# Gated cross-attention and block-sparse feed-forward: ReLU and the marks of the maxima kept in PSUM, new orders on all engines, fewer matmuls of a constant

**Profile.** One profiled execution on the slowest core, in us unless ns is written; L12 is line 12 of the kernel. 1 busy time (PEld: TensorE's weight loads), 2 busy tenths in 40 slices (PEclk: granted clock), 3 DMA queues, 4 the chain that ended last, 5 costly groups with the idle time before them and its releaser, 6 DMA issues.

```text
span 283.0 us, 3910 instructions
## 1 busy us (share of the span) xinstructions
PE 237.8 (84%) x1408; PEld 202.9 (72%) x1408; DVE 187.3 (66%) x305; ACT 119.5 (42%) x336; POOL 121.1 (43%) x133
## 2 busy tenths in 40 slices
PE   7778454969696765996899999995999999999995
PEld 3545254948585564885688988893888888988883
DVE  4988753537798775196479777563897765767532
ACT  3963265833919144326442644362445412212220
POOL 5873258086366476500752443106462321214050
PEclk9999996899899799899799999997999999999999
DMA  6999400010001000101100100120100100310102
GB/s 209 411 408 405 152 19 19 2 20 19 0 5 34 9 0 10 21 19 74 21 20 0 39 10 9 22 93 19 21 0 19 30 10 19 95 37 20 30 9 74
DMA packets 20931, 17.19 MB, mean 61 GB/s; under 512 B 16176, under 2 KB 16816, under 8 KB 20912
## 3 DMA queue, kind: packets, MB, share of 16 engines
q1 hardware_dynamic: 20480, 16.69, 18.6%
q10 hardware_dynamic: 432, 0.26, 0.3%
HBM read 11.17 MB, written 2.10 MB: 47 GB/s over the span
## 4 chain that ended last, share of the span: by engine, by line
PE 48%; DVE 24%; POOL 11%; ACT 8%; issue 4%; DMA 3%; DVEq 0%; ACTq 0%; POOLq 0%
PE ffn L337 8%; PE ffn L338 7%; PE ffn L339 7%; PE HT L337 5%; PE HT L338 5%; PE HT L339 5%; POOL w_lo L485 4%; DVE first L941 3%; POOL probs L463 2%; ACT probs L644 2%; DVE blk_max L929 2%; DVE h L954 2%; DVE is_max L931 2%; PE att L1137 2%; PE att L337 2%
## 5 line engine op out<-in xcount | busy, mean ns | idle before, releaser
L337 PE MATMUL HT<-xfT,w1T_hi 128*128 128x256 f32 x224 | 64.3, 287 | 0.0
L338 PE MATMUL HT<-xfT,w1T_hi 128*128 128x256 f32 x224 | 63.8, 285 | 0.0
L339 PE MATMUL HT<-xfT,w1T_lo 128*128 128x256 f32 x224 | 63.7, 284 | 0.0
L491 POOL TENSOR_TENSOR hT_lo<-h,hT_hi 128x512 fp32r<-128x512 f32 x28 | 37.8, 1353 | 56.3 <-ACT hT_hi L676 56.3
L337 PE MATMUL ffn<-w_hi,hT_hi 128*128 128x512 f32 x112 | 47.2, 421 | 8.5 <-POOL w_lo L485 8.1
L338 PE MATMUL ffn<-w_lo,hT_hi 128*128 128x512 f32 x112 | 46.0, 410 | 0.0
L339 PE MATMUL ffn<-w_hi,hT_lo 128*128 128x512 f32 x112 | 45.6, 407 | 0.0
L337 PEld LDWEIGHTS HT<-xfT,w1T_hi 128*128 128x128 f32 x224 | 43.3, 193 | 0.6
L338 PEld LDWEIGHTS HT<-xfT,w1T_hi 128*128 128x128 f32 x224 | 43.3, 193 | 0.4
L339 PEld LDWEIGHTS HT<-xfT,w1T_lo 128*128 128x128 f32 x224 | 43.2, 193 | 0.0
L941 DVE TENSOR_TENSOR_SCAN first<-doubling,is_max 128x512 bf16<-128x512 bf16 (+1 forms) x32 | 42.4, 1323 | 0.6
(11 more groups left out here) (179 smaller groups left out, 418.5 us busy)
## 6 DMA issues: line engine op xcount, KB each, us to landing
w_raw<-in_w1T SPq DMA_DIRECT2D x7, 512.0 KB, 8.5
w_raw<-in_w SPq DMA_DIRECT2D x7, 512.0 KB, 15.3
out<-rows SPq DMA_DIRECT2D x7, 256.0 KB, 2.3
rows<-in_x SPq DMA_DIRECT2D x1, 1024.0 KB, 18.5
c_raw<-in_c2T SPq DMA_DIRECT2D x1, 640.0 KB, 9.5
rows<-in_x SPq DMA_DIRECT2D x2, 256.0 KB, 3.8
rows<-in_x SPq DMA_DIRECT2D x1, 512.0 KB, 10.3
firstT<-first SPq DMA_TRANSPOSE x32, 2.4
```

The source lines that it names most:

```text
L337: nc.tensor.matmul(ps, lhs_hi, rhs_hi, start=start, stop=False)
L338: nc.tensor.matmul(ps, lhs_hi, rhs_lo, start=False, stop=False)
L339: return nc.tensor.matmul(ps, lhs_lo, rhs_hi, start=False, stop=stop)
L491: nc.gpsimd.tensor_tensor(hT_lo[:, m % 2, :], h[:, m % 2, :], hT_hi[:, m % 2, :].bitcast(f32), ALU.subtract).then_inc(hT_lo_ready, 1)
```

**Starting point.**

| | before |
|---|---|
| median of three runs, us | 284.65 (284.33 to 285.06) |
| profiled execution: own time, us | 284.8 |
| profiled execution: span, us | 283.0 |
| TensorE matmuls busy | 237.8 us, 84% |
| VectorE busy | 187.3 us, 66% |
| ScalarE busy | 119.5 us, 42% |
| GpSimd busy | 121.1 us, 43% |
| granted clock of TensorE, mean | 0.958 |
| matmuls of the constant (`doubling`) | 36, median 379 ns |
| HBM read, written | 11.17 MB, 2.10 MB |

**Task.**

```python
def xattn(up, down):                      # per batch: 64 x 512 and 64 x 128
    q = einsum('oc,bcn->bon', Wq, up)
    k = einsum('oc,bcm->bom', Wk, down)
    v = einsum('oc,bcm->bom', Wv, down)
    attention = softmax(einsum('bcn,bcm->bnm', q, k) / 8)
    return einsum('oc,bcn->bon', Wskip, up) + einsum('bnm,bcm->bcn', attention, v)

def ffn(x):                               # 1024 rows of 512; w1, w2t: 1792 x 512
    inter = x @ c1_w.T @ c2_w.T           # rank 16
    idx = argmax(inter in blocks of 32)   # 56 blocks, the first maximum
    h = relu(einsum('bkm,bm->bk', w1[idx], x))
    return einsum('bk,bkm->bm', h, w2t[idx])

x = x + tanh(g_xattn) * xattn(layernorm(x), ctx)
x = x + tanh(g_ffn) * ffn(layernorm(x))
```

**Modification.** ReLU writes back into the PSUM bank of HT, and the mask reads it there; so the wait for the buffer `h` moves from ReLU to the mask, and HT waits for the mask of two steps back. The marks of the maxima overwrite the low-rank product in its PSUM bank, the scan reads them there, and the bank's next writer waits for the scan. `neg_max`, `row_sum` and `inv_sum` have two buffers. The normalisations of tiles 0 and 1 and the low part of c1 move from VectorE to GpSimd. Tile 1's A and v are computed as three passes into one half of the bank. Of the matmuls of a constant the first six calls stay and thirty go. The order of the calls on all engines is rewritten, for pair 0 fully by hand.

```diff
             def relu(p, s):
                 m = step(p, s)
                 act.wait_ge(HT_done, m + 1)
-                if m >= 2:
-                    act.wait_ge(hT_lo_ready, m - 1)
-                nc.scalar.activation(h[:, m % 2, :], HT_ps[m % 2][:], ACT.Relu).then_inc(relu_ready, 1)
+                nc.scalar.activation(HT_ps[m % 2][:], HT_ps[m % 2][:], ACT.Relu).then_inc(relu_ready, 1)
...
-                nc.vector.tensor_tensor(is_max[:, 0:w].rearrange("p (b i) -> p b i", i=BLK), blocks,
-                                        blk_max[:, 0:w // BLK].unsqueeze(2).to_broadcast([P, w // BLK, BLK]),
+                nc.vector.tensor_tensor(blocks, blocks, blk_max[:, 0:w // BLK].unsqueeze(2).to_broadcast([P, w // BLK, BLK]),
                                         ALU.is_equal).then_inc(is_max_ready, 1)
...
-                nc.vector.tensor_tensor_scan(first[:, n % FIRSTS, 0:w], doubling[:, 0:w], is_max[:, 0:w], 0.0,
+                nc.vector.tensor_tensor_scan(first[:, n % FIRSTS, 0:w], doubling[:, 0:w], in_ps[n % 2][:, 0:w], 0.0,
                                              ALU.mult, ALU.add).then_inc(first_ready, 1)
...
                 dve.wait_ge(relu_ready, m + 1)
-                nc.vector.scalar_tensor_tensor(h[:, m % 2, :], flat(firstT[:, 2 * s:2 * s + 2, :]), 1.0, h[:, m % 2, :],
+                if m >= 2:
+                    dve.wait_ge(hT_lo_ready, m - 1)
+                nc.vector.scalar_tensor_tensor(h[:, m % 2, :], flat(firstT[:, 2 * s:2 * s + 2, :]), 1.0, HT_ps[m % 2][:],
                                                ALU.is_equal, ALU.mult).then_inc(h_ready, 1)
...
             def inter(t, g):
...
                 if c >= 2:
-                    pe.wait_ge(is_max_ready, c - 1)
+                    pe.wait_ge(first_ready, c - 1)
...
             def HT(p, s):
...
                 if m >= 2:
-                    pe.wait_ge(relu_ready, m - 1)
+                    pe.wait_ge(h_ready, m - 1)
...
             def turn_probs(t, half):
                 if t == 0:
                     pe.wait_ge(ident_ready, 1)
-                    pe.wait_ge(dve_probs_ready, half + 1)
-                elif t == 1 and half == 1:
-                    pe.wait_ge(dve_probs_ready, 3)
-                else:
-                    pe.wait_ge(probs_ready, 1 if t == 1 else (t - 2) * 2 + half + 2)
+                pe.wait_ge(probs_ready, t * 2 + half + 1)
```

On VectorE the first stage changes as follows (further down its calls are permuted too):

```diff
             row_max(0, 0)
             row_max(0, 1)
             AV_low(1)
             inv_sums(0, 0)
-            normalise(0, 0)
             row_max(1, 0)
             inv_sums(0, 1)
-            normalise(0, 1)
             row_max(1, 1)
+            PT_low(0, 0)
+            PT_low(0, 1)
             inv_sums(1, 0)
-            PT_low(0, 0)
             inv_sums(1, 1)
-            normalise(1, 1)
-            PT_low(0, 1)
-            dve.wait_ge(c1_hi_ready, 1)
-            nc.vector.tensor_tensor(c1T_parts[:, :, :, 1, :], ...
```

More of the change, by code:

```diff
@@ L494, in _ @@
+            identity()
+            WT_low()
             x_rstd_step(0)
-            WT_low()
+            x_rstd_step(1)
             ctx_low(1)
[L497 to L501, removed]
+            w1_high(2)
@@ L514, in _ @@
+            c2_low(0)
             rstd2_step(1)
+            mean1(2)
+            ctx_low(2)
             w1_low(5)
-            ctx_low(2)
-            mean1(2)
             w1_low(6)
             rstd1_step(2)
-            up_low(2)
             c2_low(1)
             w1_low(7)
+            mean1(3)
+            up_low(2)
+            ctx_low(3)
             w2_low(0)
+            normalise(2, 0)
             w2_low(1)
-            for p in range(NP):
+            normalise(2, 1)
+            w2_low(2)
@@ new lines, in _ @@
+            c2_low(2)
+            rstd1_step(3)
+            hT_low(0, 0)
+            w2_low(3)
+            rstd2_step(2)
+            hT_low(0, 1)
+            w2_low(4)
+            w2_low(5)
+            w2_low(6)
+            up_low(3)
+            hT_low(0, 2)
+            hT_low(0, 3)
+            normalise(3, 0)
+            normalise(3, 1)
+            w2_low(7)
+            w2_low(8)
+            c2_low(3)
+            ctx_low(4)
+            hT_low(0, 4)
+            mean1(4)
+            w2_low(9)
@@ L527, in _ @@
+            rstd1_step(4)
+            w2_low(10)
+            w2_low(11)
+            hT_low(0, 5)
+            rstd2_step(3)
+            up_low(4)
+            w2_low(12)
+            w2_low(13)
+            hT_low(0, 6)
+            for p in range(1, NP):
                 a, b = 2 * p + 2, 2 * p + 3
-                ahead = p < NP - 1
-                if ahead:
+                if p < NP - 1:
                     normalise(a, 0)
+                hT_low(p, 0)
+                if p < NP - 1:
@@ L544, in _ @@
+                if p < NP - 1:
                     up_low(b)
[L545 to L550, removed]
+                if a + 2 < TILES:
+                    rstd1_step(a + 2)
+                if p < NP - 1:
+                    normalise(b, 0)
                 hT_low(p, 3)
-                if ahead:
-                    normalise(b, 0)
+                if p < NP - 1:
@@ L720, in _ @@
-            c2_high(0)
+            ctx_high(2)
+            w1_high(4)
+            w1_high(5)
             PT_high(1, 0)
             PT_high(1, 1)
[L723 to L727, removed]
+            c2_high(0)
+            c1_high()
             w1_high(6)
-            xfT_high(1)
-            t_high(1)
-            ctx_high(2)
             w1_high(7)
             mean(2)
+            xfT_high(0)
@@ L734, in _ @@
+            t_high(0)
+            xfT_high(1)
+            ctx_high(3)
             c2_high(1)
+            t_high(1)
             centre(2)
             norm1(2)
+            mean(3)
+            AV_high(2)
             up_high(2)
+            w2_high(0)
+            c2_high(2)
             relu(0, 0)
-            AV_high(2)
-            w2_high(0)
             w2_high(1)
+            w2_high(2)
+            hT_high(0, 0)
             exps(2, 0)
+            centre(3)
             exps(2, 1)
-            for p in range(NP):
+            w1_high(8)
@@ new lines, in _ @@
+            PT_high(2, 0)
+            PT_high(2, 1)
+            relu(0, 1)
+            w2_high(3)
+            relu(0, 2)
+            w1_high(9)
+            w1_high(10)
+            hT_high(0, 1)
+            AV_high(3)
+            relu(0, 3)
+            norm1(3)
+            w2_high(4)
+            w1_high(11)
+            up_high(3)
+            w2_high(5)
+            hT_high(0, 2)
+            w2_high(6)
+            w1_high(12)
+            xfT_high(2)
+            hT_high(0, 3)
+            exps(3, 0)
@@ new lines, in _ @@
+            t_high(2)
+            c2_high(3)
+            exps(3, 1)
+            relu(0, 4)
+            w2_high(7)
+            w1_high(13)
+            ctx_high(4)
+            w2_high(8)
+            PT_high(3, 0)
+            w2_high(9)
+            PT_high(3, 1)
+            w2_high(10)
+            hT_high(0, 4)
+            relu(0, 5)
+            mean(4)
+            w2_high(11)
+            centre(4)
+            hT_high(0, 5)
+            relu(0, 6)
+            norm1(4)
+            AV_high(4)
@@ L746, in _ @@
+            w2_high(12)
+            xfT_high(3)
+            hT_high(0, 6)
+            up_high(4)
+            w2_high(13)
+            t_high(3)
+            exps(4, 0)
+            relu(1, 0)
+            exps(4, 1)
+            for p in range(1, NP):
                 a, b = 2 * p + 2, 2 * p + 3
-                ahead = p < NP - 1
+                hT_high(p, 0)
                 relu(p, 1)
-                hT_high(p, 0)
-                if ahead:
-                    ctx_high(b)
+                if p < NP - 1:
@@ L782, in _ @@
-                relu(p, 4)
[L783 to L791, removed]
+                if a + 2 < TILES:
+                    mean(a + 2)
+                hT_high(p, 2)
+                relu(p, 3)
+                if p < NP - 1:
+                    xfT_high(a)
+                    AV_high(b)
+                    up_high(b)
@@ L792, in _ @@
+                if a + 2 < TILES:
+                    centre(a + 2)
+                    norm1(a + 2)
+                if p < NP - 1:
+                    exps(b, 0)
+                hT_high(p, 3)
+                if p < NP - 1:
+                    exps(b, 1)
+                    t_high(a)
+                relu(p, 4)
                 relu(p, 5)
-                if ahead:
+                if p < NP - 1:
                     PT_high(b, 0)
@@ L856, in AV_low @@
                 A_rest(t)
+                if t == 1:
+                    v_rest(t).then_inc(AV_lo_ready, 1)
+                    return
                 v_rest(t).then_inc(AV_rest_ready, 1)
-                dve.wait_ge(AV_rest_ready, t)
+                dve.wait_ge(AV_rest_ready, t - 1)
                 for b in range(PAIR):
@@ L1006, in _ @@
             t_low(0)
+            xfT_low(1)
             find_max(0, 0)
```

(157 more changed lines are left out.)

320 lines of the change are left out of this document (150 added, 170 removed).

**Forecast.** Bounds: a VectorE and ScalarE chain before 40 us, TensorE with waits to 135 us, then TensorE's pace. Terms -1 + 3 - 7 + 1 = -4 took 284.65 to 280.6 us, range 273 to 287 us.

**Outcome.** Change in run time: -14.3%.

The kernel after takes 243.85 us (median of four runs, 242.86 to 244.97) against 284.5 us for the kernel before beside it: ratio 0.857, 95% interval 0.853 to 0.861. In the profiled executions the span fell from 283.0 to 241.0 us, 42.0 us.

What follows compares the result with a forecast made beforehand.

Steps and rivals of the forecast that it cites:

- a quarter of TensorE's 25.8 idle us: Pair 0: new orders bring the third tile's attention, low parts and v forward, returning about a quarter of idle time, -7 us.
- Later pairs: From 135 us: TensorE, busy 139.95 of 148 us, sets the pace; new waits, mostly hidden behind other matmuls, add 1 us.
- The new waits: After pair 0: HT waits for the mask two steps back, the next low-rank product for the scan; mostly hidden, +1 us.
- The forms, for which nothing was booked: Masks' input and marks in PSUM may shorten the 1477 ns scan; VectorE is off the path while TensorE is full.
- -1 us for VectorE: First stage: three normalisations leave VectorE, 3.8 us; GpSimd's pieces still in line cost 2.1 us, handing over 0.7 us.
- +3 us for the clock: First stage: with thirty of 36 constant matmuls gone, TensorE runs at 1.2 GHz for part of its length; an estimate.
- The reasoning from idle time: Between 40 and 135 us, a quarter idle, clock averaged 0.91; a first stage with more idle time should show lower.
- slow end: First stage mostly at low clock, +5 us; pair 0's HTs wait for marks and mask, orders return only 2 us: 287 us.

**Why the prediction missed the size.**

The prediction was 280.6 us with a range of 273 to 287 us; the kernel took 243.85 us. The side was right, the size was not: a gain of 4 us was forecast and one of 41 us measured.

**The main cause.** The rewritten orders carry most of the gain. Every engine works its calls in the written order, and in the old one two reciprocals of the row sums, which GpSimd and TensorE needed, stood behind two masks and the maximum, marks and scan of a group. With ReLU and the marks alone put back into SBUF, and all new orders kept, the kernel after took 254.38 us, 30.1 us under the kernel before. With pair 0's orders alone put back it took 266.49 us, 22.6 us more than the kernel after; with those of pairs 1 to 3 alone put back 252.76 us, 8.9 us more. The forms put back cost 10.5 us, and the thirty constant matmuls put back gave 241.43 us, 2.4 us less. These four differences come to 39.6 of the 40.65 us, but they are not shares of it, since the forms gave 4.4 us in the old orders and 10.5 us in the new. In the other direction, the forms and the earlier reciprocals together brought the kernel before to 260.09 us; pairs 1 and 2 then lasted 53.0 and 53.3 us, as after the whole change, and what was still missing lay in pair 0, 71.2 us against 54.5.

**Pair 0: the prediction let the orders return a quarter of TensorE's 25.8 idle us between 40 and 135 us, -7 us; the stage gained 27.3 us.** This is the step that failed most. TensorE's idle time in pair 0 went from 23.1 to 2.6 us, nearly all of it, and its busy time from 58.67 to 51.88 us. With the old order alone put back pair 0 lasted 75.1 us instead of 54.5, with the forms alone back in SBUF 62.6 us. The prediction gave no reason for the quarter. What it could have read: between 40 and 135 us VectorE was busy for 61.3 of 95 us, ScalarE for 45.7 and GpSimd for 48.7, so no engine was short of time over the stage. It also counted a wait once, where each of the six longest waits was followed by a stretch of low clock.

**Later pairs: the prediction added 1 us for new waits and booked no gain; pairs 1 and 2 gained 7.6 and 5.8 us.** It took TensorE, busy for 139.95 of 148 us from 135 us on, as the limit there. The busy share hid two things. Pairs 1 and 2 each held a wait of 3.5 us for probabilities, and the first of them ended at 135.07 us, so the window from 135 us on left it out. And the busy time held stretches near 1.2 GHz (0.97 on average for each of the two pairs). Both came from the reciprocals' place. With only the reciprocals moved, the kernel before took 15.3 us less, these waits were gone, and the two pairs lasted 53.7 us each instead of 59.6 and 58.9, at a clock of 1.00.

**The new waits, priced at +1 us.** HT's wait for the mask of two steps back is nearly hidden: in pairs 1 and 2 of the kernel after one weight load of HT waited for it, for 0.5 us, and no matmul. With the forms and their waits alone in the kernel before, these pairs lasted 59.0 and 58.9 us, as before.

**The forms, for which nothing was booked.** The reason given, that VectorE is off the path while TensorE is full, does not hold for pair 0, where TensorE was idle for 23.1 us; of the chain of work that ended last in the kernel before, 24% lay on VectorE. The forms alone gave 4.4 us in the old orders and 10.5 us in the new. They shortened three things: in the new orders the longest mask took 4141 ns with its inputs in SBUF and 690 ns with one in PSUM, the scan 1429 and 1218 ns on average, and GpSimd's normalisation 1233 and 1039 ns. Which of the three carries the gain is not shown.

**The first stage: -1 us for VectorE and +3 us for the clock, 2 us longer in sum; it became 1.2 us shorter.** The clock did fall where the prediction put it: to 0.55 between 30 and 35 us, against 1.00 with the constants back. But the loss is at most the 2.4 us between medians whose intervals overlap. The reasoning from idle time does not hold either: in the kernel before the first stage had 10.6 of 35.7 us idle at a clock of 1.00, pair 0 23.1 of 81.8 us idle at 0.90. And the low stretch came and went between executions of the same code: with nothing changed ahead of the first HT, the clock between 35 and 40 us was 1.00 in one profile and 0.50 in another. In two profiles with all 36 constants and a clock of 1.00 throughout the stage, the first HT came at 35.7 us with the old first stage and at 33.1 us with the new orders and the work moved to GpSimd, so the lighter chain was worth about 2.6 us where 1 us was booked; both are single executions.

**The range.** Its slow end adds up to 287.65 us (284.65 - 1 + 5 - 2 + 1), not 287; nothing hangs on it. Its fast end of 273 us left no room for a pair 0 that gives back nearly all of its idle time.

**Still open.** Which of pair 0's moves carry its 20 us is not settled. The early reciprocals are 3.4 us of it. A swap of two TensorE calls together with earlier parts of w2's chunks 2 and 3 gave nothing measurable on top of the reciprocals in the kernel before. That several chains must be moved together is an argument from these misses, not shown. The two buffers for maxima and sums gave nothing in pair 0's old order (75.1 against 75.2 us); whether the new orders need them was not run.

**What to carry to other kernels.**

When the busy share of the leading engine is high but its mean granted clock is under 1.00, ask what wait stands before each slow stretch: here each microsecond of waiting that was removed went with 0.4 us less of busy time. Then look not at the instruction that is waited for but at what stands in front of it on its own engine; here reciprocals of 0.2 us behind masks and a scan cost 15.3 us over the kernel. And before pricing a reordering, compare the other engines' busy time with the length of the stage: here none was short of time in pair 0, and 20.5 of its 23.1 idle us came back. But do not price a single move by the wait at which it aims: with the wait for v cut from 7.3 to 2.3 us the kernel was no faster.

**What the runs showed of the hardware.**

- A mask on VectorE took 660 to 690 ns with one input in PSUM. With both in SBUF it took up to 1781 ns (before) and 4141 ns (new orders); the longest lay beside unbroken work of GpSimd and ended 0.55 us after GpSimd paused. GpSimd gained too: its normalisation took 1261 ns on average before and 1041 ns with the forms alone.
- Overwriting a PSUM bank in place cost nothing: ReLU took 587 ns instead of 599, the marks 699 instead of 692 ns as float32 in PSUM instead of bfloat16 in SBUF.
- At the 1.2 GHz level an HT matmul of 256 columns showed 0.41 us and the next started 0.22 us later, against 0.28 and 0.12 us at a clock of 1.00.
- The granted clock at one place differs between executions of the same code: between 35 and 40 us it was 1.00 in the kernel before and 0.50 in a kernel that differs from it only behind the first HT. A difference of that size between two traces need not come from an edit.
